# Counting shape changes and giving each queue a weight in a build-time merge of attention and feed-forward work

### What is the reference?

```python
qkv = einsum('btc,oc->bto', x, w_qkv)            # q, k, v: 16 heads of 64
attn = where(causal, q @ k.T * 64**-0.5, -inf)
attn = clip(attn, -100, 100)
e = exp(attn - max(attn)); p = e / (sum(e) + 1e-6) + 1e-8; p = p / sum(p)
x = layernorm(x + (p @ v) @ w_proj.T)
P = x @ U1; H = gelu(P @ V1 + b1); Q = H @ U2
x = layernorm(x + Q @ V2 + b2)
```

### What does the change do?

Only the build-time merge changes: the instructions are the same, their order on the engines is another. A new function names the way in which a step uses TensorE's array, and a step whose shape differs from the last one's is charged 180 columns. Durations of steps and drains, arrival times of loads and delays between the engines are replaced. The causal select gets a time of its own on GpSimd. A score step may be placed a little ahead of the release of its `pt` buffer. Each queue gets a weight that is taken from its cost, and what an idle engine is worth now depends on the engine.

```diff
+RESHAPE = 180
+FILLED = 750
+EMPTIED = 350
+def shape(s):
+    if s[0] in ("st", "mf", "mr", "ms"):
+        return "rows"
+    return "columns" if s[0] in ("av", "nm") else "whole"
@@ pe_cols
-        return 2 * width(s[2], s[3]) + 150
-    return {"h": 1024, "ql": 1024, "v2": 2048, "tr": 1300, "md": 2200, "vs": 8000, "nm": 1000,
-            "mf": 650, "mr": 700, "ms": 450, "qe": 0}[k]
+        return 2 * width(s[2], s[3])
+    return {"h": 1024, "ql": 1024, "v2": 2048, "tr": 1100, "md": 1536 + RESHAPE, "vs": 4000,
+            "nm": 1024, "mf": 512, "mr": 512, "ms": 256, "qe": 0}[k]
@@ drain_cols
-        return 2 * width(s[2], s[3]) * 2.3 + 250
+        return 2 * width(s[2], s[3]) * 1.98 + 400
...
+AHEAD, CAP = 750, 750
+IDLE = {"ACT": 0.25, "DVE": 0.4, None: 0.0}
+WEIGHT = {"tail": 900, "value": 600, "score": 1200, "maximum": 800, "projection": 400}
@@ order: when a step is ready
             if nst[s] >= NPT:
-                r = max(r, got(("av",) + sts[nst[s] - NPT][1:]))
+                r = max(r, got(("av",) + sts[nst[s] - NPT][1:]) - pe_cols(s) - FILLED)
...
-            r = got(("st",) + s[1:], ("v", s[3], 1))
-            if s[3] >= 4 * s[2]:
-                r += 1600
+            r = got(("sel" if s[3] >= 4 * s[2] else "st",) + s[1:], ("v", s[3], 1))
...
-            return got(("n1", s[1]), ("pj", s[1] // 4 * 4 + 3, 1)) + 400
+            return got(("n1", s[1]), ("pj", s[1] // 4 * 4 + 3, 1))
@@ order: follow
         elif k == "n2" and s[1] < 12:
-            place(("xc", s[1] + 4), "POOL", end[s] + 35000, 5800)
+            place(("xc", s[1] + 4), "POOL", end[s] + 30000, 5600)
...
-        elif k == "cv" and s[1] == 1:
             for t in range(4):
-                place(("xc", t), "POOL", end[s] + 50000, 5800)
+                place(("xc", t), "POOL", end[s] + 40000, 5600)
@@ order: the choice
-            t = max([busy["PE"], r] + ([bank[b] for b in need] if takes else []))
-            ahead = busy[eng] - t - pe_cols(s) if eng else 0.0
-            score = (t - busy["PE"] + max(0.0, ahead - 1500) - 0.2 * min(2000, max(0.0, -ahead)), i)
+            reshape = RESHAPE if shape(s) != last else 0
+            t = max([busy["PE"] + reshape, r] + ([bank[b] for b in need] if takes else []))
+            ahead = busy[eng] - t - pe_cols(s) - FILLED if eng else 0.0
+            cost = t - busy["PE"] + max(0.0, ahead - AHEAD)
+            score = (cost - IDLE[eng] * min(CAP, max(0.0, -ahead)) - weight[i], i)
...
-            busy[eng] = max(busy[eng], busy["PE"] + 200) + drain_cols(s)
-            end[s] = busy[eng] + 200
+            busy[eng] = max(busy[eng], busy["PE"] + FILLED) + drain_cols(s)
+            end[s] = busy[eng] + EMPTIED
+            if s[0] == "st" and s[3] >= 4 * s[2]:
+                busy["POOL"] = max(busy["POOL"], busy["ACT"] + EMPTIED) + 1000
+                end[("sel",) + s[1:]] = busy["POOL"] + EMPTIED
```

More of the change, by code:

```diff
@@ L27 @@
 NPT = 8
-LAG = 4
 NNM = 3
+RESHAPE = 180
+FILLED = 750
+EMPTIED = 350
 BY_ACT = ("qk", "v", "cv", "st", "h", "tr")
@@ L124, in drain_cols @@
     if k == "st":
-        return 2 * width(s[2], s[3]) * 2.3 + 250
-    return {"qk": 1550, "v": 2600, "cv": 2600, "h": 1750, "md": 3050, "mr": 3500, "ms": 2100,
-            "mf": 3050, "nm": 1750, "vs": 1200, "pj": 6700, "tr": 2700, "u1": 3050, "q2": 3050,
-            "v2": 6700}[k]
+        return 2 * width(s[2], s[3]) * 1.98 + 400
+    return {"qk": 1420, "v": 2440, "cv": 2440, "h": 1640, "md": 2900, "mr": 3260, "ms": 2230,
+            "mf": 2900, "nm": 1570, "vs": 1000, "pj": 6930, "tr": 2840, "u1": 2900, "q2": 2900,
+            "v2": 6930}[k]
+AHEAD, CAP = 750, 750
+IDLE = {"ACT": 0.25, "DVE": 0.4, None: 0.0}
+WEIGHT = {"tail": 900, "value": 600, "score": 1200, "maximum": 800, "projection": 400}
 def order():
     streams = [tail_steps(), value_steps(), score_steps(), maximum_steps(), projection_steps()]
+    weight = [WEIGHT[k] for k in ("tail", "value", "score", "maximum", "projection")]
     at = [0] * len(streams)
@@ L141, in order @@
     out = []
[L142 to L145, removed]
+    arrive = {("x", 0): 29400, ("x", 1): 78000, ("x", 2): 151500, ("x", 3): 168800,
+              ("wv",): 137000}
+    for p, us in enumerate((16.0, 19.2, 22.7, 25.8, 35.8, 38.6, 41.7, 44.9)):
+        arrive["w", p] = us * 2370
     sts = [x for x in score_steps() if x[0] == "st"]
@@ L215, in follow @@
         if k == "e1":
-            place(("e2",) + s[1:], "DVE", end[s], 1850)
+            place(("e2",) + s[1:], "DVE", end[s], 1800)
         elif k == "pj" and s[2] == 1:
@@ L221, in follow @@
         elif k == "l1":
-            place(("n1", s[1]), "DVE", end[s], 2100)
+            place(("n1", s[1]), "DVE", end[s], 1900)
         elif k == "n1":
-            place(("nb", s[1]), "DVE", end[s], 2100)
+            place(("nb", s[1]), "DVE", end[s], 1900)
         elif k == "l2":
-            place(("n2", s[1]), "DVE", end[s], 2100)
+            place(("n2", s[1]), "DVE", end[s], 1900)
         elif k == "n2" and s[1] < 12:
-            place(("xc", s[1] + 4), "POOL", end[s] + 35000, 5800)
+            place(("xc", s[1] + 4), "POOL", end[s] + 30000, 5600)
         elif k == "v" and s[1:] == (7, 1):
-            place(("ld", 0), "SP", end[s], 50000)
+            place(("ld", 0), "SP", end[s], 45000)
         elif k == "v" and s[1:] == (11, 1):
@@ L247, in flush @@
                     busy[eng] = max(busy[eng], since) + cols
-                    end[s] = busy[eng] + 300
+                    end[s] = busy[eng] + EMPTIED
                 out.append(s)
@@ L254, in order @@
     gelu = False
+    last = None
     while any(at[i] < len(x) for i, x in enumerate(streams)) or later:
@@ L263, in order @@
                 at[i] += 1
-                place(s, "ACT", end["av", s[1], s[2], 4 * s[2] + 3], 3300)
+                place(s, "ACT", end["av", s[1], s[2], 4 * s[2] + 3] + FILLED, 3300)
                 best = "again"
@@ L291, in order @@
         out.append(s)
+        last = shape(s)
         busy["PE"] = t + pe_cols(s)
-        end[s] = busy["PE"] + 200
+        end[s] = busy["PE"]
         if need:
@@ L302, in order @@
         if s[0] == "qe":
-            busy["DVE"] = max(busy["DVE"], end[s]) + 3000
-            end[s] = busy["DVE"] + 200
+            busy["DVE"] = max(busy["DVE"], end[s] + FILLED) + 3000
+            end[s] = busy["DVE"] + EMPTIED
         if eng and not (s[0] in HALVED and s[-1] == 0):
-            busy[eng] = max(busy[eng], busy["PE"] + 200) + drain_cols(s)
-            end[s] = busy[eng] + 200
+            busy[eng] = max(busy[eng], busy["PE"] + FILLED) + drain_cols(s)
+            end[s] = busy[eng] + EMPTIED
             for b in banks[s[:-1] if s[0] in HALVED else s]:
                 bank[b] = end[s]
+            if s[0] == "st" and s[3] >= 4 * s[2]:
+                busy["POOL"] = max(busy["POOL"], busy["ACT"] + EMPTIED) + 1000
+                end[("sel",) + s[1:]] = busy["POOL"] + EMPTIED
         follow(s)
```

### What does the profiler show before the change?

The page is one execution under the profiler, slowest core; times in us unless marked ns, Lnnn a source line. Parts: engine busy times, 40 slices in busy tenths (PEclk is TensorE's granted clock), DMA queues, the critical chain, the costliest instruction groups (busy, mean ns, idle before and its releaser), DMA issues.

```text
span 981.1 us, 17057 instructions; the slowest of 8 cores (972.8 to 981.1 us)
## 1 busy us (share of the span) xinstructions
PE 840.1 (86%) x5584; PEld 313.1 (32%) x5584; DVE 549.9 (56%) x623; ACT 523.0 (53%) x716; POOL 141.5 (14%) x186
## 2 busy tenths in 40 slices
PE   3999999998787988889799889898899798998582
PEld 1444344333333333223333223333333232323230
DVE  1444334435767666766656867766566667703406
ACT  1223322333544776563577666754786667782361
POOL 3000100003304000331300041003000220000400
PEclk9999999998899999899799989999999989998797
DMA  8999240104300112500011420000022500000022
GB/s 128 169 167 108 37 80 1 23 1 116 100 2 1 44 44 87 172 2 1 1 62 68 139 78 1 1 2 1 10 77 87 172 2 1 1 2 1 0 87 86
DMA packets 9873, 53.01 MB, mean 54 GB/s; under 512 B 1216, under 2 KB 1216, under 8 KB 6720
## 3 DMA queue, kind: packets, MB, share of 16 engines
q0 software_dynamic: 2592, 17.83, 12.4%
q1 hardware_dynamic: 7200, 34.10, 10.1%
HBM read 61.36 MB, written 12.58 MB: 75 GB/s over the span
## 4 chain that ended last, share of the span: by engine, by line
PE 72%; DVE 9%; issue 7%; ACT 6%; DMA 3%; POOL 1%; DVEq 0%; ACTq 0%; POOLq 0%; SPq 0%
PE PU L501 12%; PE AVP L614 8%; PE PU L596 7%; PE PU L485 6%; PE PU L514 6%; PE PU L632 6%; PE AVP L619 5%; PE PU L600 5%; PE PU L669 4%; PE PU L682 4%; DVE mxs L767 3%; ACT pt L878 2%; PE PU L654 2%; PE PU L553 2%; DVE st L734 1%
## 5 line engine op out<-in xcount | busy, mean ns | idle before, releaser
L878 ACT ACTIVATE pt<-PU 128x1024 bf16<-128x1024 f32 (+1 forms) x320 | 282.3, 894 | 199.6 <-PE PU L600 195.7
L767 DVE TENSOR_REDUCE mxs<-PU 128x2 f32<-128x1024 f32 x192 | 233.5, 1224 | 118.2 <-PE PU L485 114.5
L614 PE MATMUL AVP<-pt,v_all 128*64 128x512 bf16 (+3 forms) x640 | 121.4, 374 | 32.5 <-POOL pt L956 21.6
L956 POOL TENSOR_SCALAR_AFFINE_SELECT pt<-pt 128x256 bf16<-128x256 bf16 x128 | 52.4, 416 | 627.8 <-ACT pt L878 626.9
L596 PE MATMUL PU<-q_all,k_all 64*128 64x512 bf16 (+3 forms) x640 | 117.4, 363 | 20.0 <-ACT pt L878 6.2
L501 PE MATMUL PU<-x_bf,wqk_bf 128*128 128x512 bf16 x512 | 118.5, 384 | 16.6 <-DMA wqk_bf<-wqk 16.1
L600 PE MATMUL PU<-negm,c 64*128 64x512 bf16 (+3 forms) x640 | 116.6, 358 | 0.0
L619 PE MATMUL AVP<-pt,ones 128*64 128x512 bf16 (+3 forms) x640 | 115.9, 358 | 0.0
L485 PE MATMUL PU<-k_all,q_all 64*128 64x512 bf16 (+3 forms) x576 | 99.6, 361 | 18.0 <-ACT pt L878 6.5
L919 ACT ACTIVATE H_bf<-PU,b_sb 128x512 bf16<-128x512 f32 x128 | 82.5, 686 | 19.0 <-PE PU L669 17.7
L614 PEld LDWEIGHTS AVP<-pt,v_all 128*64 128x64 bf16 x640 | 38.1, 110 | 129.2 <-issue 122.4
(11 more groups left out here) (78 smaller groups left out, 767.7 us busy)
## 6 DMA issues: line engine op xcount, KB each, us to landing
w<-w SPq DMA_DIRECT2D x16, 1024.0 KB, 4.9
xr<-xr SPq DMA_DIRECT2D x16, 512.0 KB, 7.5
out<-xr SPq DMA_DIRECT2D x16, 512.0 KB, 3.6
x_bf<-xc POOLq DMA_DIRECT2D x4, 1024.0 KB, 41.6
wqk_bf<-wqk POOLq DMA_DIRECT2D x8, 512.0 KB, 25.8
w<-w POOLq DMA_DIRECT2D x1, 4096.0 KB, 97.9
wv_bf<-wv POOLq DMA_DIRECT2D x2, 1024.0 KB, 46.4
wp<-wp POOLq DMA_DIRECT2D x1, 2048.0 KB, 17.4
```

What stands on the lines that cost most here:

```text
L614: e.matmul(AVP[r:r + 64, 512 - w:512], v_all[:, o:o + 64], buf[:, 512 * h:512 * h + w], start=(j == 0), stop=(j == 4 * c + 3), skip_group_ ...
L767: e.reduce_max(partial(p)[:, :, ii, 2 + kc:3 + kc], both(s), axis=AX.X).then_inc(s_ud, 1)
L878: e.activation(pt[n % NPT][:, :].rearrange("q (h w) -> q h w", h=2)[:, :, 0:w], both(s, w), AF.Exp).then_inc(s_ua, 1)
```

### How fast was the old version?

| quantity | value |
|---|---|
| time before, median of 3 runs | 981.41 us (980.98 to 983.64) |
| the profiled execution: its time | 982.75 us |
| its span, slowest core (core 0) | 981.1 us |
| spans of the 8 cores | 972.8 to 981.1 us |
| mean granted TensorE clock of the cores | 0.954 to 0.962 |
| busy: TensorE | 840.1 us (86%) |
| busy: VectorE | 549.9 us (56%) |
| busy: ScalarE | 523.0 us (53%) |
| busy: GpSimd | 141.5 us (14%) |
| chain that ended last: TensorE | 72% of the span |
| chain: VectorE, issue, ScalarE | 9%, 7%, 6% |

### What was expected?

TensorE was taken to bound the kernel from about 200 to 900 us; 11 to 15 us from shape changes plus 8 to 10 us from select waits, less 6 us, left about 16 us saved: 965 us, range 946 to 984 us.

### What happened to the run time?

The edit saved 5.0% of the run time.

The changed kernel took 934.35 us (median of 5 runs, 933.3 us the lowest) against 982.23 us before (median of 5 runs). That is 47.9 us less. The ratio is estimated at 0.9498, with a 95% interval of 0.9483 to 0.9514; the two medians divided give 0.9512. In some executions of any kernel here the cores of one die run slower at a lower granted clock; the ratios leave these out, and leaving them out of the medians too would move none of them by more than 1.4 us.

The account below looks back on a forecast made before the run.

Parts of the forecast that it names:

- Where the work is bound: From about 200 to 900 us TensorE bounds the kernel; the last 82 us are a serial tail that order barely shortens.
- Fewer changes of shape, 11 to 15 us saved: In TensorE's busy time, charging changes drops a quarter to a third of some 640, costing 45 us: 11 to 15 us.
- Half of the waits for the causal select, 8 to 10 us: Value matmuls wait 21.6 us for GpSimd's select; giving it its own time in the model saves 8 to 10 us.
- Six us taken off for new waits at the banks: Longer runs of one shape fill the banks and make new waits, so 6 us come off the saving.
- the other 60 us of idle time: Rest of TensorE's some 81 us idle over seven stretches, beyond the 21.6 us of select waits; no saving was counted.
- The way to the other side: Scores first, late value steps and early residual loads make 20 to 25 us of waits: about 990 us; slower, chance 0.15.

### Why was the prediction right in direction and wrong in size?

The forecast was 965 us, with a range of 946 to 984 us; measured were 934.35 us against 982.23 us. The forecast's sum was 11 to 15 us from fewer changes of the array's shape and 8 to 10 us from shorter waits for the causal select, less 6 us for new waits, with nothing for the clock. The direction came out, but not by that sum: its largest term had the wrong sign, and the gain lies mostly in waits and in the clock, which it hardly counted.

**The main cause.** TensorE waits less: between its first and last matmul the time in which it neither streams columns nor changes its shape, called waits here, fell from 156.0 to 113.8 us (42 us). Of that 24 us lie before the value matmuls, 12 us before the scores and 7 us before the maxima. The granted clock also stayed up more: half the length of the stretches at 1.2 GHz is 13.7 us instead of 32.4 us (19 us; by streamed columns alone 14 us, with 5 us more then in the waits). Against this stand 117 more changes of the array's shape at 0.10 us, 12 us. Together that is 48.5 us less from the first to the last matmul, beside the measured 47.9 us.

**Where the work is bound: right.** TensorE stayed the busiest engine of the middle (92.1 of 100 us from 500 to 600 us, VectorE 71.6 and ScalarE 66.9), and from the start of the last chunk's output projection to the end it is 90 us in both kernels.

**Fewer changes of shape, 11 to 15 us saved: wrong in sign.** The step "charging a change, with scores and maxima the two heaviest attention queues, should drop a quarter to a third" failed. The changes rose from 799 to 916. The weights alternate the queues more than the charge of 180 columns holds them together: without the charge the list had 896 changes, so beside the weights the charge of 180 did not lower the count. Without the weights the list had 683 changes and with the charge tripled 643, and both were slower, at 997.29 and 1033.05 us. It also failed as a way to reason: a change costs 0.10 us, but a step with nothing ready behind it costs more. With the tripled charge one run of maxima made five waits of 0.65 to 1.16 us in 6 us, where one change in between would have cost 0.10 us. The term's two factors were off as well. It put a change at 0.07 us, which is the distance to a step without a change that itself took 0.03 us longer than its columns; over its columns a change has a median of about 0.10 us. And it let all score and value steps alternate, 640 changes, where the trace of the kernel before has 431 between row halves and column halves and 368 to or from the whole array.

**Half of the waits for the causal select, 8 to 10 us: mis-sized.** These waits fell from 21.6 to 2.1 us, so 19.5 us. The reason given, that the merge now counts the select's own time, fits only the first half: with all new durations but the old rule of choice they were 13.0 us. With the new rule on the old durations, where the select has no time of its own, they were 6.4 us. So the rule of choice shortens them too.

**Six us taken off for new waits at the banks: wrong.** Waits before scores and maxima fell, by 19 us. The sum had given a saving to one named wait alone and had left the other 60 us of idle time as they were. Waits where a long run of one shape fills the banks do exist, as the kernel with the charge tripled shows (201.7 us of waits in all), but the changed kernel has more changes and so not such runs.

**The clock: missing.** The prediction had a granted clock of 0.95 from 500 to 600 us before it and made nothing of it. Over the runs the low clock's cost mostly follows the waits: 13.7 us at 113.8 us of waits, about 21 us at 122 to 125, 51.2 us at 201.7. It isn't strict: with no charge for a change it cost 42.7 us at 136.5 us of waits. Why that list has the lower clock is open.

**The way to the other side.** It feared that the weights would put scores first, hold value steps back from the tail and block GpSimd with the loads of the residual. This did not come: the waits for GpSimd's select fell to 2.1 us, the waits before value matmuls from 39.6 to 15.5 us, and the tail kept its 90 us.

**Which part did it.** No single one. The new durations with the old rule took 984.83 us and the new rule on the old durations 976.18 us, against 934.35 us for both. Without the weights it took 997.29 us, with the delays between engines put back to 200 columns 985.33 us, without the charge 982.94 us. Part of the gain belongs to the exact constants: the score weight at 1220 instead of 1200 gave 971.87 us, the charge at 190 instead of 180 gave 945.72 us, one delay at 700 instead of 750 gave 951.79 us. So of the 48 us such small shifts keep 11 to 37 us, by the mean of the three (956.5 us) some 26 us; the other 11 to 38 us come from a list that these constants happen to give. The merge's own account points the same way. Where `order()` ends, it has TensorE at 857.6 us in the changed kernel (its columns taken at 2.4 GHz) and at 860.4, 877.8 and 883.6 us with the delay of 700, the charge of 190 and the weight of 1220; the kernel before stands at 885.5 us, on its old durations. So the changed list is the shortest of these four in the account as well, though the account has the delay of 700 ahead of the charge of 190 and the chip has not. Whether the constants were chosen for it can't be read from the runs, and how far lists of this rule spread is not settled by three of them. That the parts work together because each keeps the merge's account true (a bank taken to be free too early makes a wait, and the weights then choose on a wrong account) is argued, not shown.

### What carries over to other kernels?

When the order of work is made by a greedy merge, judge a new order by the time that the bounding engine waits, and not by the count of one cost; a rule that saves 0.10 us a time can make waits of 1 us. A change of a constant by 2 to 7% moved this kernel by 11 to 38 us, though the three neighbours were still faster than the kernel before, so a single timing says little of what a part of such a rule is worth: time some neighbours of both kernels before you credit it. And since a neighbour has the same instructions (its waits must only not run in a circle), timing a few dozen lists and keeping the shortest may itself be a way to gain; that was not tried here.

### What did the hardware show that was not expected?

- Each change between whole, row-halved and column-halved use of the array cost 0.096 to 0.109 us in the median, in every direction, against 0.003 us over all passes with no change. The Trainium skill, "TensorEngine Tiling (Array Packing)", Key Properties, says that changing the tiling mode drains TensorE. The traces agree that each such change costs time, with this as the size; they don't show what TensorE does in it.
- The clock can fall without any long pause. In the kernel with the tripled charge TensorE was busy for 2.58 of 6 us, with no single pause over 1.2 us, and the granted clock then read 0.51 for 14 us: two matmuls of 512 columns took 1.01 us there, against 0.59 us in the kernel before at 511.8 us, where the clock was 2.4 GHz:

```profile
511.76 0.59 PE L682 MATMUL PU<-H_bf,w 128*128 128x512 bf16 x2
```

- A drain started about 0.31 us (ScalarE) and 0.28 us (VectorE) after the columns of the matmul that it had waited for, and TensorE 0.15 to 0.25 us after the end of a drain that it had waited for. The old merge had taken 0.08 us (200 columns) for both.
- All eight cores ran dense matmuls, and in every trace kept here the records of the clock hold only its two levels, 1.2 and 2.4 GHz; the means over the cores of the changed kernel were 0.974 to 0.982.
